# Ten stages in a row on one core: laying each stage's tiles beside those of the stage in front, and asking for its weights and first tiles there

## The chip, the cores and the metric

The kernel runs on one core of a Trainium2 chip. Its program has five instruction streams that wait for each other through semaphores: TensorE (PE), VectorE (DVE), ScalarE (ACT), GpSimd (POOL) and SyncE (SP). SP computes nothing and issues the DMAs. The metric is the device time of one execution in microseconds (us).

## The reference

Four blocks, each as `x = layernorm(x + block(x))`, on 8 x 1024 rows of 256 numbers:

```python
x = _layernorm(x + attention(x, qkv_w, qkv_b, proj_w, proj_b))        # 16 heads of 16
x = _layernorm(x + local_transformer(x, wqkv, q_scale, k_scale, wo, ln_g, ln_b, w1, b1, w2, b2))
x = _layernorm(x + ttt(x, down_w, wq, wk, wv, wo, W1, b1, lr_w, up_w, ...))
x = _layernorm(x + x @ W.T + b + (x @ V_r.T) @ C.T)
```

The second block has two layers of windowed attention (8 heads of 64, windows of 128 rows) and of a gated feed-forward layer, `a * gelu(g)` with `a, g = split(layernorm(h) @ w1 + b1)`, 682 hidden columns in each half. The third is a scan of 64 steps over chunks of 16 tokens, in which each head's 128x128 weight is updated at every step.

## The kernel before

`model` (L2508) calls ten stages one behind the other, each a function of its own:

- `attn_project` (prefix pj, L91): q, k, v of 16 chunks of 512 rows, q and k split into bfloat16 parts; results to DRAM (`parts`, `values`).
- `attn_core` (co, L236): scores, softmax and values of 32 items (8 sequences, 4 groups of heads); `heads` and `recips` to DRAM.
- `attn_close` (cl, L574): 16 chunks; `share_out` (PE, L662) needs a chunk's `heads` and `recips`, then projection, residual, layernorm.
- `window_attn` (wa0, wa1, L768): 64 tiles of 128 rows; its constants are `w`, `w_out`, `idf`, the rotary tables `tab`, `mask` and `scales`.
- `gated_ffn` (gf0, gf1, L1193): 16 chunks of 512 rows. The layernorm's gain is folded into the weights (`wg`, L1423) and its offset into the bias: `lb_wide` times `w` in 12 groups of 4 matmuls (L1318) into two PSUM tiles in turn, each group read by one VectorE add (L1427) before its tile is used again.
- `ttt_project` (tp, L1514): 16 chunks; eight stores a chunk, to `kq`, `rec` (three of them) and `xq`.
- `ttt_scan` (ts, L1820): 64 steps, tiles in a ring of 4.
- `ttt_close` (tc, L2213): 16 chunks, with the last block of the reference.

A stage is a `Stage` (L23): its SBUF and PSUM tiles and semaphores, and one block with a program for each engine. Within a program, `pipelined` (L54) writes the loop: each step is a function with a lag, the first turns and the last are written out. Between two stages stands what `Stage.__exit__` does:

```python
left = self.stack.__exit__(*what)                    # block ends: every engine drains
self.nc.clear_and_free_semaphores(self.sems)
self.nc.all_engine_barrier()
```

The tiles are given back there, and the next stage takes the same memory. So each stage's SP program begins with its constants and its first tiles, and ends with a wait until its last stores have landed. SP issues all DMAs, in the order of its program; a wait in front of one holds up all behind it. POOL's program begins with clears (constants such as `power`, `zero`, rows of ones).

Of the kernel before, what the change touches and what calls it, by code (L numbers as in the profile page):

```python
# [1 line left out]

# [20 lines left out]
class Stage:  # L23
# [3 lines left out]
    def __init__(self, nc, name):  # L27
        self.nc, self.name, self.stack, self.sems = nc, name, ExitStack(), []

    def __enter__(self):  # L30
        self.stack.__enter__()
        return self

    def __exit__(self, *what):
        left = self.stack.__exit__(*what)
        self.nc.clear_and_free_semaphores(self.sems)
        self.nc.all_engine_barrier()  # L37
        return left

    def sb(self, name, shape, dt=F32):  # L40
        return self.stack.enter_context(self.nc.sbuf_tensor(f"{self.name}_{name}", list(shape), dt))
# [8 lines left out]
    def block(self):  # L50
        return self.stack.enter_context(self.nc.Block())

# [38 lines left out]
def attn_project(nc, xT, wqkvT, qkv_b_col, vb_row, parts, values):  # L91

    with Stage(nc, "pj") as st:
        w = st.sb("w", [P, DC, 3 * D])
        bcol = st.sb("bcol", [P, 4])
        vb = st.sb("vb", [P, D])
        x = [st.sb(f"x{i}", [P, DC, CH]) for i in range(2)]
        full = st.sb("full", [P, 4, CH])
        rest = st.sb("rest", [P, 4, CH])
        split = [st.sb(f"split{i}", [P, 3, 4, CH], BF16) for i in range(2)]  # L100
        v = [st.sb(f"v{i}", [P, TPC, HA, 2 * EA]) for i in range(2)]
        pqk = [st.ps(f"pqk{m}", [P, CH]) for m in range(4)]
        pv = [st.ps(f"pv{j}", [P, 2, D]) for j in range(2)]
        w_in = st.sem("w_in")
        x_in = [st.sem(f"x_in{i}") for i in range(2)]
        x_free = st.sem("x_free")
        qk_mm = st.sem("qk_mm")
        v_mm = st.sem("v_mm")
        biased = st.sem("biased")
        part1 = st.sem("part1")  # L110
        dve = st.sem("dve")
        v_done = st.sem("v_done")
        ones_set = st.sem("ones_set")
        passed = st.sem("passed")
        stored = [st.sem(f"stored{i}") for i in range(2)]
# [3 lines left out]
        def _(sp):  # L119
            sp.dma_start(w[:], wqkvT.rearrange("(c p) n -> p c n", p=P)).then_inc(w_in, 16)  # L120
            sp.dma_start(bcol[:], qkv_b_col).then_inc(w_in, 16)
            sp.dma_start(vb[:], vb_row.to_broadcast([P, D])).then_inc(w_in, 16)
# [22 lines left out]
            pipelined(sp, NC, [(load, 0), (store, 1)])  # L145
# [29 lines left out]
        @blk.scalar  # L175
        def _(act):
            act.sem_inc(biased, 4)
            act.wait_ge(w_in, 48)

            def bias(t, k, p):  # L180
                for m in range(4):
                    act.wait_ge(qk_mm, t * 4 + m + 1)
                    act.wait_ge(dve, t * 12 + m * 3 + 1)
                    act.wait_ge(part1, t * 4 + m + 1)
                    act.activation(full[:, m], pqk[m][:], ACT.Identity, bias=bcol[:, m:m + 1]).then_inc(biased, 1)

            pipelined(act, NC, [(bias, 0)])

        @blk.gpsimd
        def _(pool):  # L190
            for p in range(2):
                pool.memset(v[p][:, :, :, EA:], 1.0).then_inc(ones_set, 1)
            pool.sem_inc(part1, 4)
# [40 lines left out]


def attn_core(nc, parts, values, ident, heads_out, recips_out):  # L236
# [38 lines left out]
    with Stage(nc, "co") as st:  # L275
        q1 = [st.sb(f"q1_{i}", [P, 4, L], BF16) for i in range(2)]
        k1 = [st.sb(f"k1_{i}", [P, 4, L], BF16) for i in range(2)]
        q2 = [st.sb(f"q2_{i}", [P, 4, L], BF16) for i in range(2)]
        k2 = [st.sb(f"k2_{i}", [P, 4, L], BF16) for i in range(2)]
        v = [st.sb(f"v{i}", [P, KT, P]) for i in range(2)]  # L280
        probs = [st.sb(f"probs{i}", [P, 4, CH]) for i in range(4)]
        neg_max = [st.sb(f"neg_max{i}", [P, 4 * KT]) for i in range(2)]
        left = st.sb("left", [P, 4 * KT])
        least = st.sb("least", [P, 4 * KT])
        shift = st.sb("shift", [P, SHIFT_ROWS, 4 * KT], BF16)
        shift_t = [st.sb(f"shift_t{i}", [SHIFT_ROWS * 4 * KT, P], BF16) for i in range(2)]
        idb = st.sb("idb", [P, P], BF16)
        idf = st.sb("idf", [P, P])
        o_sb = [st.sb(f"o_sb{i}", [P, CH]) for i in range(2)]
        total = [st.sb(f"total{i}", [P, EA]) for i in range(2)]  # L290
        recip = [st.sb(f"recip{i}", [P, EA]) for i in range(2)]
# [4 lines left out]

        const_in = st.sem("const_in")
        idb_done = st.sem("idb_done")
        ones_set = st.sem("ones_set")
        in1 = [st.sem(f"in1_{i}") for i in range(2)]  # L300
        in2 = [st.sem(f"in2_{i}") for i in range(2)]
        shift_in = [st.sem(f"shift_in{i}") for i in range(2)]
        row_mm = st.sem("row_mm")
        maxed = st.sem("maxed")
        dve = st.sem("dve")
        shift_mm = st.sem("shift_mm")
        col_mm = st.sem("col_mm")
        col_read = st.sem("col_read")
        v_mm = st.sem("v_mm")
        o_read = st.sem("o_read")  # L310
        stored = [st.sem(f"stored{i}") for i in range(2)]
        gathered = [st.sem(f"gathered{i}") for i in range(2)]
        recip_done = st.sem("recip_done")
        recip_out = [st.sem(f"recip_out{i}") for i in range(2)]
        passed = st.sem("passed")
# [3 lines left out]
        def _(sp):  # L319
            sp.dma_start(idf[:], ident).then_inc(const_in, 16)  # L320

            def load_stack(dst, which, part_of, t, sem):

                for g, part in enumerate(part_of):
                    src = parts[part, which].rearrange("b m r n -> (b m r) n")[bass.ds(t * 4 * EA, 4 * EA), :]
                    sp.dma_start(dst[EA * g:EA * (g + 1)], src.rearrange("(h e) n -> e h n", e=EA)).then_inc(sem, 16)

            def load1(t, k, p):
                sp.wait_ge(row_mm, t * UNITS + UNITS)
                sp.sem_inc(passed, 1)  # L330
                load_stack(q1[p], 0, Q_PART, t, in1[p])
                load_stack(k1[p], 1, K_PART, t, in1[p])

            def load2(t, k, p):
                sp.wait_ge(v_mm, t * TURNS + V_CREDIT - TURNS)
                sp.sem_inc(passed, 1)
                load_stack(q2[p], 0, Q_PART, t, in2[p])
                load_stack(k2[p], 1, K_PART, t, in2[p])
                sp.dma_start(v[p][:], values.rearrange("b g n c -> (b g n) c")[bass.ds(t * L, L), :].rearrange("(a r) n -> r a n", r=P)
                             ).then_inc(in2[p], 16)  # L340
# [39 lines left out]
            load1(0, 0, 0)  # L380
            load1(1, 0, 1)
            load2(0, 0, 0)
# [110 lines left out]
        def _(pool):  # L493
            for p in range(2):
                pool.memset(k2[p][ROWS:K2], 1.0).then_inc(ones_set, 1)
                pool.sem_inc(stored[p], 64)

# [72 lines left out]


# [3 lines left out]
def attn_close(nc, x, heads, recips, proj_wT, proj_b_row, ident, x1):  # L575

    with Stage(nc, "cl") as st:
# [2036 lines left out]
```

## Time and profile before

| | |
|---|---|
| median of three executions | 6207.98 us (6207.89 to 6217.70) |
| the profiled execution | 6212.15 us |
| its span, first to last instruction | 6210.3 us |
| mean granted TensorE clock | 0.96 of full speed |
| busy: PE, DVE, ACT, POOL | 91%, 63%, 51%, 31% of the span |
| DMA | 511.25 MB, 82 GB/s over the span |

Busy time is summed over the whole span; the ten stages have different limits, so it says little of any one of them. The page's 40 slices are 155 us each and show stages, not what lies between them. For that the trace is asked for windows: in a row of that view stand the window, its length, and for each engine its busy time and number of instructions.

### The profile page before, as it was taken

The page shows a single profiled execution, that of the slowest core. Times are in us where ns is not written, and L with a number is a line of the kernel's source. Part 1 is how long each engine was busy: PE and PEld are TensorE (multiplying, and loading weights), DVE is VectorE, ACT ScalarE, POOL GpSimd, SP SyncE. Part 2 cuts the span into 40 slices and gives each one's busy share as a digit, 9 for nine tenths or more (in the row PEclk, how much of TensorE's full clock was granted, in tenths as well). Part 3 has the DMA queues.
Part 4 walks back from the last instruction along what each step waited for, and adds up shares of the span by engine and source line. Part 5 has one row for each costly group of instructions (what it writes and reads, how often), then busy time and mean ns, then how long its engine had stood idle before and what let it go on. Part 6 is the DMA issues. An engine that isn't in the chain of part 4 may idle for free. (4 is left out here: it accounts for less than half of the span.)

```text
span 6210.3 us, 122351 instructions
## 1 busy us (share of the span) xinstructions
PE 5638.2 (91%) x34096; PEld 3167.9 (51%) x34096; DVE 3910.7 (63%) x9492; ACT 3158.6 (51%) x7319; POOL 1919.5 (31%) x2131
## 2 busy tenths in 40 slices
PE   8799999999986999998999799999899989788577
PEld 4222222222224666665555466666555556566466
DVE  6788888888835666665222366666433334488687
ACT  2177777777753666664111366666411112266566
POOL 2100000000014666665011266666412100066454
PEclk9799999999998999998999899999899999899888
DMA  7755665566524100001111100000212127655332
GB/s 228 160 78 78 85 89 83 78 85 87 85 74 144 31 30 27 30 30 56 48 51 37 42 30 28 30 30 28 73 56 66 47 91 241 208 165 163 122 98 78
DMA packets 536092, 511.25 MB, mean 82 GB/s; under 512 B 79228, under 2 KB 440368, under 8 KB 535984
## 3 DMA queue, kind: packets, MB, share of 16 engines
q1 hardware_dynamic: 535984, 509.95, 34.3%
q8 instruction: 50, 0.82, 0.1%
q14 instruction: 58, 0.48, 0.0%
HBM read 331.67 MB, written 176.78 MB: 82 GB/s over the span
## 5 line engine op out<-in xcount | busy, mean ns | idle before, releaser
L509 DVE TENSOR_REDUCE co_neg_max<-co_row_ps 128x1 f32<-128x1024 f32 x1024 | 1218.7, 1217 | 257.8 <-PE co_row_ps L405 255.7
L478 ACT ACTIVATE co_probs<-co_col_ps 128x512 f32<-128x512 f32 x2048 | 1117.8, 598 | 419.8 <-PE co_col_ps L422 393.3
L422 PE MATMUL co_col_ps<-co_q,co_k 99*128 99x512 bf16 x2048 | 706.5, 382 | 9.4 <-ACT co_probs L478 6.6
L1090 POOL TENSOR_TENSOR wa_probs<-wa_probs,wa_recip 128x512 f32<-128x512 f32 x512 | 521.4, 1039 | 465.8 <-DVE wa_recip L1131 465.8
L405 PE MATMUL co_row_ps<-co_k,co_q 96*128 96x512 bf16 x2048 | 632.6, 391 | 33.1 <-DMA co_k<-qk_parts 26.3
L1119 DVE CUSTOM_DVE_ANT_0 wa_sim<-wa_s_ps,wa_mask 128x256 f32<-128x256 f32 x1024 | 375.7, 414 | 405.7 <-PE wa_s_ps L950 386.4
L1011 ACT ACTIVATE wa_probs<-wa_sim,wa_low 128x256 f32<-128x256 f32 x1024 | 511.0, 501 | 196.5 <-DVE wa_low L1119 196.5
L431 PE MATMUL co_o_ps<-co_probs,co_v 128*32 128x512 f32 x4096 | 545.5, 604 | 57.5 <-DVE co_o_sb L534 54.1
L1364 ACT ACTIVATE gf_ge<-gf_g_ps,gf_bias 128x512 f32<-128x512 f32 x192 | 131.8, 686 | 825.2 <-PE gf_g_ps L1338 825.2
L422 PEld LDWEIGHTS co_col_ps<-co_q,co_k 99*128 99x128 bf16 x2048 | 195.3, 96 | 656.4 <-ACT co_probs L478 431.1
L695 POOL MEMSET cl_zero<- 8x256 f32 x1 | 0.3, 301 | 1595.7 <-POOLq L37 1595.7
L919 PE MATMUL wa_qk_ps<-wa_w,wa_hT 128*128 128x512 f32 x1024 | 481.9, 614 | 1.0 <-ACT wa_hT L1000 1.0
L1073 POOL TENSOR_TENSOR wa_inv<-wa_ssq,wa_power 128x8 f32<-128x8 f32 x256 | 418.9, 1636 | 139.5 <-DVE wa_ssq L1158 125.9
L1031 ACT COPY wa_pT<-wa_p_ps 128x512 f32<-128x512 f32 x512 | 274.8, 589 | 322.2 <-PE wa_p_ps L964 322.2
L1338 PE MATMUL gf_g_ps<-gf_hT,gf_wg 128*128 128x512 f32 (+1 forms) x768 | 367.2, 601 | 22.5 <-DVE gf_hg L1458 21.2
L1458 DVE SCALAR_TENSOR_TENSOR gf_hg<-gf_a_ps,gf_bias,gf_ge 128x512 f32<-128x512 f32 x192 | 142.6, 749 | 386.2 <-PE gf_a_ps L1338 385.0
L1338 PE MATMUL gf_a_ps<-gf_hT,gf_wg 128*128 128x512 f32 (+1 forms) x768 | 361.5, 593 | 0.0
L1349 PE MATMUL gf_y_ps<-gf_v,gf_hg 128*128 128x256 f32 x1536 | 339.9, 381 | 2.5 <-DVE gf_hg L1458 2.0
L405 PEld LDWEIGHTS co_row_ps<-co_k,co_q 96*128 96x128 bf16 x2048 | 197.8, 99 | 239.5 <-DVE co_neg_max L509 47.6
L1349 PEld LDWEIGHTS gf_y_ps<-gf_v,gf_hg 128*128 128x128 f32 x1536 | 289.2, 190 | 48.4 <-issue 6.8
L919 PEld LDWEIGHTS wa_qk_ps<-wa_w,wa_hT 128*128 128x128 f32 x1024 | 187.0, 193 | 232.8 <-issue 230.9
L1078 POOL TENSOR_TENSOR wa_unit<-wa_turned,wa_inv 128x512 f32<-128x512 f32 x256 | 266.9, 1043 | 114.6 <-POOL wa_inv L1073 113.0
(226 smaller groups left out, 9851.5 us busy)
## 6 DMA issues: line engine op xcount, KB each, us to landing
co_q<-qk_parts SPq DMA_DIRECT2D x384, 128.0 KB, 9.7
co_k<-qk_parts SPq DMA_DIRECT2D x384, 128.0 KB, 12.6
ts_rc<-rec SPq DMA_DIRECT2D x63, 641.0 KB, 4.1
qk_parts<-pj_split SPq DMA_DIRECT2D x96, 256.0 KB, 2.8
rec<-tp_recs SPq DMA_DIRECT2D x16, 1028.0 KB, 5.6
values<-pj_v SPq DMA_DIRECT2D x64, 256.0 KB, 3.5
co_v<-values SPq DMA_DIRECT2D x32, 512.0 KB, 14.9
wa_xr<-x SPq DMA_DIRECT2D x128, 128.0 KB, 2.0
```

Source lines behind the costliest of these rows:

```text
L405: mm = pe.matmul(row_ps[u % 2][:, half], q1[p][0:ROWS, h, qt * P:(qt + 1) * P], k1[p][0:ROWS, h, half * CH:(half + 1) * CH], start=True, s ...
L422: pe.matmul(col_ps[pos % 3][:], k2[p][0:K2, h, kt * P:(kt + 1) * P], q2[p][0:K2, h, qc * CH:(qc + 1) * CH], start=True, stop=True).then_in ...
L431: mm = pe.matmul(o_ps[32 * h:32 * h + 32, :], v[p][:, kt, 32 * h:32 * h + 32], probs[m % 4][:, h], start=(kt == 0), stop=(kt == KT - 1))
L478: act.activation(probs[m % 4][:, h], col_ps[place(m, h) % 3][:], ACT.Exp, scale=float(EA) ** -0.5).then_inc(col_read, 1)
L509: ve.tensor_reduce(neg_max[p][:, u:u + 1], row_ps[u % 2][:].rearrange("r a n -> r (a n)"), AXX, ALU.max, negate=True).then_inc(maxed, 1)
L919: mm = pe.matmul(qk_ps[i][:], hT[p][:, c], w[:, c, i * INNER:(i + 1) * INNER], start=(c == 0), stop=(c == DC - 1))
L1011: act.activation(probs[p][:, h], sim[:, h], ACT.Exp, bias=low[:, h:h + 1], scale=-1.0, accum_out=total[:, h:h + 1]).then_inc(exped, 1)
L1073: pool.tensor_tensor(inv[:, i], ssq[:, i], power[:], ALU.pow).then_inc(inv_done[i], 1)
L1090: pool.tensor_tensor(part, part, recip[:, 2 * g:2 * g + 2].rearrange("r (h e) -> r h e", e=1).to_broadcast([P, 2, 2 * WIN]), ALU.mult).the ...
L1119: ve.tensor_tensor_reduce(out=sim[:, h], in0=s_ps[j][:, g % 2], in1=mask[p][:], scale=-1.0, scalar=3e38, op0=ALU.add, op1=ALU.min, accum_o ...
L1338: mm = pe.matmul(bank[0:M_ROWS[m], :], wg[:, c, lo:lo + M_ROWS[m]], hT[p][:, c], start=(c == 0), stop=(c == DC - 1))
L1349: mm = pe.matmul(y_ps[j][:, a], hg[:, m, lo:lo + P], v[:, m], start=(m == 0), stop=(m == MT - 1))
```

## The change

1. `Stage` gets a `side`, left and right in turn, and its tiles are taken from that end of SBUF, so that those of a stage and of the next live side by side. PSUM is still taken when a stage runs. `__exit__` becomes `close`, with the same drain, clear of semaphores and barrier.
2. Each stage function now returns a `Job` with `run`, `clear`, `constants` and `first`, and `run(after)` calls those of the next job within its own programs: `clear` at the start of POOL's, `constants` on SP at the second turn of the loop (in `attn_core` after the loads of item 1, in the scan at step 4), `first` at the end.
3. `first` stands where the stage's stores are issued but not all waited for: on SP, in `attn_close` and `window_attn` before the waits for the last stores, in `gated_ffn` between the two, in `ttt_project` and the scan behind the loop. In `attn_core` it is on SP before the last store of `recips`. In `attn_project` it is on ACT, behind its last bias add.
4. `attn_core` loads the second stack of item 0 before the first stack of item 1. `attn_close` loads its x tiles 0 and 1 with the constants, and `heads` and `recips` of tiles 0 and 1 in `first`.
5. `ttt_project` waits for each of its results before its own store, where it waited for all six and then issued all eight.
6. `gated_ffn` keeps all 12 bias sums in two PSUM banks at once (columns 64 apart); VectorE adds them in 4 instructions instead of 12, and folds the weights behind measuring chunk 0 instead of before. PE waits for the adds and for `wg` at the first hidden product.

```diff
-    def __exit__(self, *what):
-        left = self.stack.__exit__(*what)
+    def close(self):
+        self.stack.close()
         self.nc.clear_and_free_semaphores(self.sems)
         self.nc.all_engine_barrier()
-        return left
...
+class Job:
+    stage: Stage
+    run: Callable
+    clear: Callable = nothing
+    constants: Callable = nothing
+    first: Callable = nothing
...
+    job = makers[0]("left")
+    for n, make in enumerate(makers[1:] + [lambda side: Job(None, None)]):
+        following = make(("right", "left")[n % 2])
+        job.run(following)
+        job.stage.close()
+        job = following
```

In `attn_close` (SP's program; the other stages are alike):

```diff
+    def first(eng):
+        for t in range(2):
+            load_h(eng, t, 0, t)
...
             def load(t, k, p):
+                if isinstance(t, int) and t < 2:
+                    if t == 1:
+                        after.constants(sp)
+                    return
                 sp.wait_ge(hT_done, t * DC + DC)
...
             pipelined(sp, NC, [(load, 0), (store, 4)])
             sp.wait_ge(zeros_out, 16)
+            after.first(sp)
             for p in range(2):
                 sp.wait_ge(stored[p], 16 * NC // 2 + 16)
```

In `ttt_project` the store, and in `gated_ffn` VectorE's new `fold`:

```diff
+                for done, count in ((u_done, t * 4 + 4), (lr_out, t + 2), (ct_done, t * 4 + 6)):
+                    sp.wait_ge(done, count)
...
+                sp.wait_ge(tk_done, t * 4 + 8)
...
+                sp.wait_ge(tq_done, t * 2 + 4)
...
+            def fold(t, k, p):
+                if not (isinstance(t, int) and t == 0):
+                    return
+                for c in range(DC):
+                    ve.tensor_scalar(wg[:, c], w[:, c], lg[:, c:c + 1], None, ALU.mult).then_inc(wg_done, 1)
+                for half in range(2):
...
+                    ve.wait_ge(bias_mm, at + 1)
+                    sums = a_ps[half][:, 0:64 * MT].rearrange("r (m n) -> r m n", m=MT)[:, :, 0]
+                    ve.tensor_tensor(bias[:, part], sums[:, 0:MT - 1], b1[:, part], ALU.add).then_inc(bias_done, 1)
...
-            steps = [(measure, 0), (gate(range(0, 3)), 1), (normalise, 0), (gate(range(3, MT)), 1), (add, 1)]
+            steps = [(measure, 0), (fold, 0), (gate(range(0, 3)), 1), (normalise, 0), (gate(range(3, MT)), 1), (add, 1)]
```

SP's order where `attn_core` ends and `attn_close` begins, before (a row is one instruction of the program, or several alike with their count):

```order
L357 DMA heads<-co_o_sb 16x512 x4
L362 DMA recips<-co_recip 128x16
L35 UNCONDITIONAL_BRANCH
L619 UNCONDITIONAL_BRANCH
L621 DMA cl_w<-proj_wT 128x2x256
L622 DMA cl_bias<-proj_b_row 128x256
L623 DMA cl_idf<-ident 128x128
L625 DMA x<-cl_zero 8x256
L632 DMA cl_recip<-recips 4x512 x4
L634 DMA cl_h<-heads 128x2x512
L638 DMA cl_xr<-x 128x4x256
```

and now:

```order
L400 DMA heads<-co_o_sb 16x512 x4
L669 DMA cl_recip<-recips 4x512 x4
L671 DMA cl_h<-heads 128x2x512
L669 DMA cl_recip<-recips 4x512 x4
L671 DMA cl_h<-heads 128x2x512
L405 DMA recips<-co_recip 128x16
L46 UNCONDITIONAL_BRANCH
L695 UNCONDITIONAL_BRANCH
L918 DMA wa_idf<-ident 128x128
L920 DMA wa_w<-wqkv 128x1536 x2
L922 DMA wa_tab<-rope 128x8x64 x4
```

with, behind the rest of `window_attn`'s constants:

```order
L931 DMA wa_mask<-masks 128x256
L932 DMA wa_w_out<-wo 128x4x256
L934 DMA x<-wa_zero 8x256
L669 DMA cl_recip<-recips 4x512 x4
L671 DMA cl_h<-heads 128x2x512
L675 DMA cl_xr<-x 128x4x256
```

`attn_close`'s constants have gone into `attn_core`. Its loads of `heads` and `recips` for two tiles now stand ahead of `attn_core`'s last store of `recips`, and all of `window_attn`'s constants ahead of the loads for its third tile.

VectorE's order where `gated_ffn` begins, before:

```order
L1420 COPY gf_lb_wide<-gf_lb 128x128
L1423 TENSOR_SCALAR gf_wg<-gf_w,gf_lg 128x1364 x2
L1427 TENSOR_TENSOR gf_bias<-gf_a_ps,gf_b 128x1 x5
L1427 TENSOR_TENSOR gf_bias<-gf_a_ps,gf_b 42x1
L1427 TENSOR_TENSOR gf_bias<-gf_a_ps,gf_b 128x1 x5
L1427 TENSOR_TENSOR gf_bias<-gf_a_ps,gf_b 42x1
L1435 BN_STATS gf_stats<-gf_x 128x6 x4
L1440 BN_AGGR gf_mv<-gf_stats 128x2 x4
```

and now:

```order
L1523 COPY gf_lb_wide<-gf_lb 128x128
L1546 BN_STATS gf_stats<-gf_x 128x6 x4
L1551 BN_AGGR gf_mv<-gf_stats 128x2 x4
L1553 TENSOR_SCALAR gf_var<-gf_mv 128x4
L1530 TENSOR_SCALAR gf_wg<-gf_w,gf_lg 128x1364 x2
L1537 TENSOR_TENSOR gf_bias<-gf_a_ps,gf_b 128x5
L1538 TENSOR_TENSOR gf_bias<-gf_a_ps,gf_b 42x1
```

The measuring of chunk 0 (`gf_stats`, `gf_mv`, `gf_var`) has moved in front of the folding and of the adds.

## Rows read from the trace of the kernel before

**Rows 1.** Windows, from each stage's first DMA issue to its first computing instruction.

```profile
core 0: us, PE busy (x) PEld busy (x) DVE busy (x) ACT busy (x) POOL busy (x), PEclk, DMA share, GB/s
217.69:231.85 14.16, 0.00 (x1) 0.03 (x2) 1.73 (x1) 0.00 (x0) 7.04 (x2) 0.50 0.98 136
1820.20:1827.75 7.55, 0.00 (x0) 0.03 (x1) 0.28 (x1) 0.00 (x0) 0.34 (x2) 0.50 0.64 184
1944.03:1961.77 17.74, 0.00 (x0) 0.00 (x0) 0.00 (x1) 0.00 (x0) 1.26 (x4) 0.50 0.83 213
2915.36:2926.31 10.95, 0.00 (x0) 0.00 (x0) 0.00 (x1) 0.00 (x0) 1.05 (x4) 0.56 0.82 258
3471.04:3489.01 17.97, 0.00 (x0) 0.00 (x0) 0.00 (x0) 0.00 (x0) 1.26 (x4) 0.50 0.81 211
4445.81:4456.50 10.69, 0.00 (x0) 0.00 (x0) 0.00 (x0) 0.00 (x0) 1.05 (x4) 0.50 0.83 254
5033.96:5045.98 12.02, 0.00 (x0) 0.00 (x0) 0.00 (x1) 0.00 (x0) 0.00 (x0) 0.50 0.50 148
5395.74:5405.46 9.72, 0.00 (x0) 0.00 (x0) 0.00 (x0) 0.00 (x0) 3.75 (x8) 0.50 0.45 96
5833.63:5844.35 10.72, 0.00 (x0) 0.00 (x0) 0.00 (x1) 0.00 (x0) 0.60 (x3) 0.50 0.69 188
```

**Rows 2.** Windows, from a stage's last computing instruction to the next one's first issue.

```profile
208.20:217.69 9.49, 0.00 (x0) 0.00 (x0) 0.00 (x0) 0.00 (x0) 0.00 (x0) 0.59 0.87 268
...
5380.70:5395.74 15.04, 0.00 (x0) 0.00 (x0) 0.00 (x0) 0.00 (x0) 0.00 (x0) 0.51 0.84 280
...
sum 48.46, PE 0.00 PEld 0.00 DVE 0.00 ACT 0.00 POOL 0.00; mean PE 0.00 PEld 0.00 DVE 0.00 ACT 0.00 POOL 0.00
```

**Rows 3.** Windows of whole stages: attn_close, window_attn, ttt_project, ttt_scan.

```profile
1824.00:1940.00 116.00, 97.43 (x320) 62.56 (x320) 73.00 (x225) 33.07 (x64) 53.49 (x32) 0.88 0.68 215
1962.00:2912.00 950.00, 932.06 (x6016) 621.70 (x6016) 635.12 (x1925) 602.21 (x1664) 600.95 (x512) 0.99 0.09 28
...
5046.00:5380.00 334.00, 326.71 (x1536) 223.59 (x1536) 161.84 (x349) 81.33 (x145) 0.00 (x0) 0.98 0.66 213
5406.00:5830.00 424.00, 340.28 (x6884) 270.95 (x6884) 342.41 (x1538) 277.56 (x898) 268.63 (x765) 0.99 0.49 157
```

**Rows 4.** Timeline of SP at the end of attn_project.

```profile
start us, us, engine line op out<-in xcount [idle before <-releaser]
207.03 3.48 SPq L136 DMA_DIRECT2D qk_parts<-pj_split  x6
```

**Rows 5.** Timeline of ACT there.

```profile
202.31 0.69 ACT L185 ACTIVATE pj_full<-pj_pqk,pj_bcol 128x512 f32<-128x512 f32 x1 [1.03 <-PE pj_pqk L159]
```

**Rows 6.** Timeline of SP from attn_core into attn_close.

```profile
1817.72 0.35 SPq L362 DMA_DIRECT2D recips<-co_recip  x1
...
1833.65 0.39 SPq L634 DMA_DIRECT2D cl_h<-heads  x1
```

**Rows 7.** Timeline of PE in attn_close, the third tile.

```profile
1840.05 1.98 PE L662 MATMUL cl_share_ps<-cl_recip,cl_spread 16*128 16x512 f32 x4
```

**Rows 8.** Timeline of SP where window_attn begins, first and last of 17 constants.

```profile
1944.03 0.83 SPq L853 DMA_DIRECT2D wa_w<-wqkv  x2
...
1957.62 0.33 SPq L867 DMA_DIRECT2D x<-wa_zero  x1
```

**Rows 9.** Timeline of PE where gated_ffn begins.

```profile
2926.68 10.12 PE L1318 MATMUL gf_a_ps<-gf_lb_wide,gf_w 128*128 128x64 f32 x48 [14.77 <-DVE gf_lb_wide L1420]
```

**Rows 10.** Timeline of DVE there.

```profile
2937.02 1.40 DVE L1435 BATCH_NORM_STATS2 gf_stats<-gf_x 128x6 f32<-128x256 f32 x4
...
2940.41 2.42 DVE L1448 TENSOR_SCALAR gf_xn<-gf_x,gf_mv,gf_rstd 128x256 f32<-128x256 f32 x1 [1.23 <-POOL gf_rstd L1392]
```

**Rows 11.** Timeline of SP at the end of ttt_project, first and last store.

```profile
5380.75 2.29 SPq L1606 DMA_DIRECT2D kq<-tp_kqT  x4
...
5386.34 1.34 SPq L1614 DMA_DIRECT2D xq<-tp_tq  x1
```

**Rows 12.** Windows behind two seams, gated_ffn's start and attn_core's.

```profile
2916.60:2950.80 34.20, 16.18 (x61) 12.96 (x62) 10.90 (x37) 2.76 (x4) 6.70 (x5) 0.50 0.52 158
...
209.90:295.20 85.30, 54.10 (x109) 8.44 (x109) 61.61 (x56) 3.03 (x6) 7.04 (x2) 0.50 0.79 121
```

More of the change, by code:

```diff
@@ L187, in _ @@
             pipelined(act, NC, [(bias, 0)])
+            after.first(act)
         @blk.gpsimd
@@ L192, in _ @@
                 pool.memset(v[p][:, :, :, EA:], 1.0).then_inc(ones_set, 1)
+            pool.wait_ge(ones_set, 2)
+            after.clear(pool)
             pool.sem_inc(part1, 4)
@@ L273, in reads_before @@
         return t * READS + (0, 1, -1)[pos]
[L275 to L291, printed above, removed]
+    st = Stage(nc, "co", side)
@@ L647, in _ @@
             sp.wait_ge(zeros_out, 16)
+            after.first(sp)
             for p in range(2):
@@ L752, in _ @@
             pipelined(ve, NC, [(divide, 0), (add, 1), (moments, 1), (offsets, 2)])
+    return Job(st, run, clear, constants, first)
 HB, EB = 8, 64
@@ L802, in window_attn, with first, run @@
+    def first(eng):
+        for t in range(2):
+            load_x(eng, t, 0, t)
+    def run(after):
         ty_ps = st.ps("ty_ps", [P, 2, D])
@@ L892, in _ @@
             sp.wait_ge(zeros_out, 16)
+            after.first(sp)
             for p in range(2):
@@ L1184, in _ @@
                                (invert(0), 1), (soften(2), 1), (soften(3), 1), (copy_k, 0)])
+    return Job(st, run, clear, constants, first)
 HID = int(D * 4 * 2 / 3)
@@ L1496, in _ @@
             pipelined(ve, NC, steps)
+    return Job(st, run, clear, constants, first)
 HC, EC = 2, D // 2
@@ new lines, in ttt_project @@
+    st = Stage(nc, "tp", side)
+    wd = st.sb("wd", [P, DC, D])
+    wkq = st.sb("wkq", [P, DC, 2 * D])
+    wvs = st.sb("wvs", [P, DC, D])
+    wu = st.sb("wu", [P, DC, D + HC])
+    db = st.sb("db", [P, DC])
+    gain = st.sb("gain", [P, D])
+    shift = st.sb("shift", [P, D])
+    bias = st.sb("bias", [P, D + HC])
+    idx = st.sb("idx", [P, TM])
+    inv_pos = st.sb("inv_pos", [P, TM])
+    last = st.sb("last", [P, 1])
+    half = st.sb("half", [P, SQ])
+    mask = st.sb("mask", [P, P])
+    coef = st.sb("coef", [P, HC * P])
@@ L1544, in ttt_project, with first, run @@
+    def first(eng):
+        load_x(eng, 0, 0)
+    def run(after):
         recs = [st.sb(f"recs{i}", [P, TPC, REC]) for i in range(2)]
@@ L1926, in store, with next_rec @@
+            def next_rec(t, k, p):
+                if outside(t) or early(t, RING):
+                    return
+                for h in range(HC):
+                    sp.wait_ge(w_mm[h], t - RING + 1)
+                    sp.sem_inc(passed, 1)
+                load_rec(sp, t, p)
+                if early(t, RING + 1):
+                    after.constants(sp)
             def store(t, k, p):
@@ L2064, in _ @@
                 pool.sem_inc(stored[p], 16)
[L2065 to L2071 removed]
+            after.clear(pool)
             def root(h):
@@ L2200, in _ @@
                                (at(gradient, 0), 1), (at(scaled, 1), 1)], peel=1, lead=LEAD, unroll=RING)
+    return Job(st, run, clear, constants, first)
 RANK = 32
@@ new lines, in ttt_close @@
+    st = Stage(nc, "tc", side)
+    w = [None] + [st.sb(f"w{i}", [P, DC, D]) for i in (1, 2, 3)]
+    raw = [st.sb(f"raw{i}", [P, DC, D]) for i in range(2)]
+    col = st.sb("col", [P, 4, DC])
+    wide = st.sb("wide", [P, 2, DC, P])
+    bias = [st.sb(f"bias{i}", [P, D]) for i in range(3)]
+    gain = st.sb("gain", [P, D])
+    vt = st.sb("vt", [P, D])
+    ct = st.sb("ct", [P, D])
+    idf = st.sb("idf", [P, P])
+    power = st.sb("power", [P, TPC * HC])
+    z_in_sb = [st.sb(f"z{i}", [P, TPC, D]) for i in range(2)]
@@ L2505, in _ @@
             pipelined(ve, NC, [(f(i), NORM_LAG[i]) for f, i in order])
+    return Job(st, run, clear, constants, first)
 def model(nc, d, y):
```

1125 lines of the change are left out of this document (598 added, 527 removed).

## Prediction

> **What bounds the kernel now.** I read the 40 slices of the page first. TensorE is busy 91% of the span; its slices dip where the core's softmax sets the pace and where stages meet, and ten stages have nine such seams. So I read the windows view at the seams. A seam has two halves. The first runs from the last computing instruction of a stage to the first DMA issue of the next: last stores, drain, barrier. The nine halves are 48.46 us together [rows 2]. The second half runs from that issue to the first computing instruction: weights, tables and first tiles are asked for and waited for. These nine windows show no matmul, next to no VectorE and ScalarE work, and a granted clock of about 0.50 [rows 1], the lower of TensorE's two levels (1.2 of 2.4 GHz); their lengths add to 111.52 us. This second half is what the change can remove. Third come the stages that would have to take in the issues: which of them have idle time on SP and on the DMA engines. window_attn keeps TensorE busy 932.06 of 950 us with a DMA share of 0.09, ttt_project 326.71 of 334 with 0.66; attn_close is busy 97.43 of 116 with 0.68 and the scan 340.28 of 424 with 0.49 [rows 3]. Issues in window_attn should be hidden, those in attn_close are doubtful.
>
> **The change, seam by seam.** All sums are made against the profiled execution of 6212.15 us, which is 4.2 us above the median of the three runs, 6207.98; the gain is taken off the median. Drain, semaphore clear and barrier stay, so I take the first half of a seam as unchanged but for two seams. In the second half an engine still has to begin: I leave 0.3 us for that at each of the seven seams priced in full below, 2.1 us (an estimate: about one DMA issue, 0.33 to 0.39 us in [rows 6, 8]). POOL's clears, up to 7.04 us in these windows [rows 1], move into the stage ahead and cost nothing there, POOL being idle for over a third of it at the fullest host [rows 3]; without that cover they would come back one by one.
>
> *Project to core, -6.* ScalarE now issues the twelve loads of tile 0 behind its last bias add, which ends at 203.0 [rows 5]. SP's stores of the last chunk go out from 207.03 on [rows 4], and the barrier waits for them. If the loads cost nothing the gain is the whole window, 14.16 less 0.6 for what is left, 13.5 [rows 1]. But those loads alone hold the DMA engines at a share of 0.98 at 136 GB/s in that window [rows 1], and the stores hold them at 0.87 and 268 GB/s in the one before [rows 2]. If the two add up, the stores land that much later, with some 2.8 us won: the loads fill some 11.4 of those 14.16 us, 0.95 us each (an estimate: the window less about 2.8 us until the first load moves). I take -6, nearer to adding up, since both windows are nearly full; the gain above the low end is the DMA time left idle between ScalarE's last add and SP's first store. The Trainium skill's page "DMA: Bandwidth & Descriptors", section "Issuing engines are not separate DMA queues", says that DMAs started by different engines run on the same 16 DMA engines and interleave, so that issuing from several saves issue time alone; by it the term would be the low end, -2.8, and the two shares of rows 1 and 2 lean to its side. No run here shows both streams at once.
>
> *Core to close, and close itself, +6.* Here SP gets ten issues (heads and recips of tiles 0 and 1) **ahead of** the last store of recips, which went out at 1817.72 and has to land before the barrier [rows 6]. At about 0.35 us an issue [rows 6, 8] ten are some 3.5 us, and two loads of heads are in the DMA queues in front of the store's landing: the barrier falls near 1825.5 instead of 1820.2, and the first matmul at 1826.5 instead of 1827.75 [rows 1]: 1 us won. Then attn_close is the host of window_attn's constants, at its second turn. These are the 17 issues from 1944.03 to 1957.95 in the seam of before, 13.9 us of SP [rows 8]. What is queued behind them on SP is the heads load of tile 2, and TensorE waits for that: before, it was issued at 1833.65 and its first matmul ran at 1840.05, 6.4 us later [rows 6, 7]. Now the load cannot be issued before 1825.5 + 13.9 + 1.7 = 1841, so tile 2 runs at about 1846 to 1847: +6 to +7 against before. At best (SP gets to it early and the tiles catch up later, as the stage's TensorE is 84% busy) it is -1, at worst the whole 13.9 us are paid. I take +6.
>
> *Close to window_attn, -17.7, and gated_ffn to window_attn, -18.0.* The whole second halves, 17.74 and 17.97 us [rows 1]: constants long there, the first x tiles asked for before the stage's last stores are waited for. For the second seam gated_ffn is the host, for gated_ffn window_attn is. I cost the host at nothing: SP in window_attn has one turn per 14.8 us (950 us over 64 tiles) [rows 3], in gated_ffn a longer one, of four tiles at once, and both load two turns ahead. Without that cover each seam would give back 7 to 14 us once.
>
> *window_attn to gated_ffn, -14.3 and -14.1.* The second halves are 10.95 and 10.69 us [rows 1]. In addition the order within gated_ffn changes: the 48 bias matmuls hold TensorE 10.12 us [rows 9], and VectorE measured tile 0 only behind the last bias add, at 2937.02, to normalise at 2940.41 [rows 10]. Now it measures beside those matmuls: 3.39 us less. The matmuls themselves are as many; twelve adds are now four, which saves nothing on TensorE's path, as the adds lay beside its groups. The folding of the weights moves behind measuring, also beside the matmuls.
>
> *gated_ffn to ttt_project, -12.0; scan to ttt_close, -10.7* [rows 1]. The hosts, gated_ffn and the scan, load two turns and four steps ahead. Core takes in attn_close's few constants near its start, project core's one.
>
> *ttt_project to scan, -14.7.* The second half is 9.72 us [rows 1]. The first half is the longest of all, 15.04 us at 280 GB/s [rows 2], because all stores of the last tile waited for its last result: issued 5380.75 to 5387.68 [rows 11], although most were ready. tq, the last to be ready, is written where that half begins, at 5380.7. With the stores split, only xq's own 1.34 us follow: SP is done at 5382.0, 5.7 us earlier. If the DMA engines stay the limit (share 0.84) nothing is won; I take 5, as they waited for SP in that stretch. The scan's first loads now lie behind these stores and ahead of the barrier, which can eat the rest.
>
> The sum: -6 + 6 - 17.7 - 18.0 - 14.3 - 14.1 - 12.0 - 10.7 - 14.7 = -101.5, plus 2.1 for the starts: -99.4. From 6207.98 that is **6108 us** (1.6%).
>
> **The rivals.**
> *The hosts pay.* The constants' issues hold up loads that are needed, and the two prefetches into full DMA engines win nothing: attn_close pays its whole 13.9 (+8), project to core nothing (+6), the split stores nothing (+5), the scan, which hosts ttt_close's constants at a share of 0.49, some 7 us: 6108 + 26 = 6134. For it: attn_close's DMA share of 0.68 and its wait for heads; against: the long stages are nearly empty of DMA.
> *The clock stays up.* After the seam at 2912 TensorE runs at 0.50 for 34.2 us and is busy in 16.18 of them [rows 12]. If the shorter pauses no longer bring the clock down at the two such seams, about 8 us each come on top: 6092. Against: the other seams are at 0.50 already when the second half begins [rows 1], and the first half stays.
> *The other side: slow starts.* Each stage now begins from a cold clock with work at once, and in core such a start stayed at 0.50 for 85.3 us with TensorE busy 54.10 of them [rows 12], against 34.2 in gated_ffn. If the eight other stages took as long, 51 us more at half clock, each costing half, are 8 x 25.5 = 204 us: 6312. It decides from 25 us more a stage on. Against: core's own start was held back by VectorE, and the long stages keep TensorE at 98% busy, as gated_ffn does when its clock comes back.
>
> **How the numbers follow.** Forecast 0.72, hosts 0.14, clock 0.10, slow starts 0.04. The forecast's own range is 6096 to 6122: the ends of the project term (+3 and -7), of the split stores (+5 and -1) and of attn_close (+8 and -7) on it, not all at once. The range 6082 to 6132 also takes in the clock case and the nearer half of the hosts' case; left out are 0.04, 0.07 and some 0.05 beyond. A measurement here can tell about 0.2%, 12 us. Only slow starts end above: faster 0.95, same 0.01, slower 0.04.
>
> **What would show it.** In the profile after: windows between a stage's first half and its first matmul of 1 to 2 us at the seven seams that I price in full; TensorE's wait for heads at the third tile of attn_close, some 8 us long, with SP issuing window_attn's tables just before; the last store of recips behind two heads loads, and landing near 1824; the last stores of project landing later than 216, as co_q loads run beside them; xq's store issued within 2 us of tq. I am wrong if attn_close shows no such wait, if window_attn or the scan shows waits for DMA at its second turn, if a first half has grown by more than 3 us at another seam, or if the granted clock stays at 0.50 for much over 40 us behind a seam.

## The result and the profile after

The changed kernel takes 6130.37 us (median of four executions, 6126.62 to 6132.49) against 6209.72 for the kernel before, measured beside it: a ratio of 0.9869, 95% interval 0.9852 to 0.9886. That is 79 us less, where 99 were forecast: 22 us above the forecast, and 1.6 us inside the upper end of the range. The profiled execution has a span of 6130.4 us and a mean granted clock of 0.966.

The nine seams are short now. The windows of the changed kernel run from each stage's last computing instruction to the first of the next, so each row here covers both halves of a seam ([rows 1] and [rows 2] have them apart); the columns are those of [rows 1].

```profile
211.88:228.68 16.80, 0.00 (x1) 0.03 (x2) 0.23 (x1) 0.00 (x0) 0.10 (x1) 0.50 0.93 218
1834.16:1844.18 10.02, 0.00 (x0) 0.00 (x0) 0.00 (x1) 0.00 (x0) 0.00 (x0) 0.50 0.41 122
1968.70:1973.20 4.50, 0.00 (x0) 0.00 (x0) 0.00 (x0) 0.00 (x0) 0.07 (x1) 0.50 0.72 218
2924.09:2927.81 3.72, 0.00 (x0) 0.00 (x0) 0.01 (x2) 0.00 (x0) 0.25 (x2) 1.00 0.61 175
3464.51:3469.18 4.67, 0.00 (x0) 0.00 (x0) 0.01 (x2) 0.00 (x0) 0.07 (x1) 0.85 0.56 168
4419.25:4423.34 4.09, 0.00 (x0) 0.00 (x0) 0.00 (x1) 0.00 (x0) 0.00 (x0) 1.00 0.54 160
4989.37:4994.98 5.61, 0.00 (x0) 0.00 (x0) 0.00 (x0) 0.00 (x0) 0.69 (x4) 0.50 0.56 179
5328.02:5336.69 8.67, 0.00 (x0) 0.00 (x0) 0.01 (x2) 0.00 (x0) 0.00 (x0) 0.50 1.01 341
5760.83:5765.50 4.67, 0.00 (x0) 0.00 (x0) 0.00 (x0) 0.00 (x0) 0.00 (x1) 0.50 0.65 194
...
sum 62.75, PE 0.00 PEld 0.03 DVE 0.25 ACT 0.00 POOL 1.18; mean PE 0.00 PEld 0.00 DVE 0.03 ACT 0.00 POOL 0.13
```

62.75 us against 111.52 + 48.46 = 159.98: the seams alone gave 97 us. So the missing time must lie inside the stages. I cut both executions at each stage's last computing instruction (and at attn_core's first matmul) and took the differences:

| from the end of the stage in front to the end of | before | after | difference | forecast |
|---|---|---|---|---|
| attn_project (from the span's start) | 208.1 | 211.9 | +3.8 | 0 |
| attn_core's first matmul | 23.7 | 16.8 | -6.9 | -6 |
| attn_core, from that matmul | 1585.1 | 1605.5 | **+20.3** | 0 |
| attn_close | 123.0 | 134.5 | **+11.5** | +6 |
| window_attn, first layer | 972.3 | 955.4 | -17.0 | -17.4 |
| gated_ffn, first layer | 554.6 | 540.4 | -14.1 | -14.0 |
| window_attn, second layer | 975.9 | 954.7 | -21.1 | -17.7 |
| gated_ffn, second layer | 587.1 | 570.1 | -17.0 | -13.8 |
| ttt_project | 350.7 | 338.7 | -12.1 | -11.7 |
| ttt_scan | 450.0 | 432.8 | -17.2 | -14.4 |
| ttt_close | 373.3 | 362.9 | -10.4 | -10.4 |
| sum | | | -80.2 | -99.4 |

(The forecasts have the 0.3 us of a start taken off.) attn_project's +3.8 is scatter: its end lay between 206.5 and 211.9 us in the ten profiles of changed kernels taken for this study, with nothing altered in it but the issuer of twelve loads, and at 208.1 and 211.3 us in two profiles with its code of before.

attn_core's +20.3 is the surprise: its steady loop is the same code. Two views show where it goes. The first is the waits of ScalarE between 500 and 1500 us in the changed kernel (what waited for what, us in all, times, longest); the second line has no counterpart before:

```profile
ACT co_probs L522 <- PE co_col_ps L466: 236.8, 325, 2.6
ACT co_probs L522 <- issue: 27.5, 9, 3.2
```

The second is what the instruction queue moved between 232 and 1800 us (packets, MB, share of the DMA engines), in the kernel before:

```profile
q14 instruction: 11, 0.09, 0.0%
```

and in the changed kernel:

```profile
q14 instruction: 75, 0.61, 0.2%
```

The timeline of ScalarE shows one of these waits, at the first exponential of a turn of its loop, where nothing that the profile knows of is waited for:

```profile
719.95 1.25 ACT L522 ACTIVATE co_probs<-co_col_ps 128x512 f32<-128x512 f32 x2 [0.61 <-PE co_col_ps L466]
724.37 3.04 ACT L522 ACTIVATE co_probs<-co_col_ps 128x512 f32<-128x512 f32 x6 [3.17 <-issue]
```

ScalarE's code is fetched anew at each turn of the loop, which it was not before. The change put twelve instructions in front of that loop, the load issues of `attn_core`'s `first`.

The wait itself is only a part of the loss. From one branch of the loop to the next, ScalarE's thirteen turns took 95.57 us each before. Now seven take 96.2 to 96.6 us and six 98.1 to 98.3, 21.4 us more in all. In these six, and in no other, the granted clock falls to 0.50 for 3.4 us, 5 to 6 us behind the branch. So of the 3 us of a wait only 0.9 are lost in the turns without such a fall, and some 10 of the 21.4 us come with the lower clock.

In attn_close the stall that the prediction named is there. SP, then PE, in the changed kernel (columns as in [rows 4]):

```profile
1838.55 0.40 SPq L405 DMA_DIRECT2D recips<-co_recip  x1
1843.95 0.33 SPq L918 DMA_DIRECT2D wa_idf<-ident  x1
...
1845.28 6.50 SPq L922 DMA_DIRECT2D wa_tab<-rope  x4
...
1859.53 0.40 SPq L671 DMA_DIRECT2D cl_h<-heads  x1
```

```profile
1845.70 7.16 PE L733 MATMUL cl_share_ps<-cl_recip,cl_spread 16*128 16x512 f32 x8 [16.19 <-DVE cl_spread L786]
...
1864.80 3.77 PE L733 MATMUL cl_share_ps<-cl_recip,cl_spread 16*128 16x512 f32 x4 [6.39 <-DMA cl_h<-heads]
1868.50 6.29 PE L742 MATMUL cl_y<-cl_w,cl_hT 128*128 128x256 f32 x16
1874.71 1.98 PE L733 MATMUL cl_share_ps<-cl_recip,cl_spread 16*128 16x512 f32 x4
1876.62 3.72 PE L742 MATMUL cl_y<-cl_w,cl_hT 128*128 128x256 f32 x16
```

The third tile's matmuls come 6.4 us late, and then take 3.77 and 6.29 us where the fourth's take 1.98 and 3.72: the granted clock is at 0.50 once more, from 1863.5 us on for 10.2 us.

### The profile page after: what moved, and what is told of

It reads as the page before. It is cut to its first block and busy times, and to the rows that moved or that the text cites. A ratio compares the mean times of both kernels' runs of the same rounds, so it can differ in the third digit from the quotient of the medians.

```text
span 6130.4 us, 122333 instructions
## 1 busy us (share of the span) xinstructions
PE 5653.2 (92%) x34096; PEld 3169.3 (52%) x34096; DVE 3906.1 (64%) x9476; ACT 3158.9 (52%) x7319; POOL 1922.3 (31%) x2131
## 6 DMA issues: line engine op xcount, KB each, us to landing
co_v<-values SPq DMA_DIRECT2D x32, 512.0 KB, 14.5
```

## Experiments

### Where a loop lies in the instruction stream

Two theories for attn_core: its code now lies differently, so that the loop's is fetched again at each turn; or the loads (their order, ScalarE's own queue) delay it. The first run gives the kernel before nothing but twelve more instructions:

```diff
+        pad = st.sem("pad")
...
         def _(act):
+            for _ in range(12):
+                act.sem_inc(pad, 1)
+
             def copy_shift(t, k, p):
```

> The kernel before, with twelve semaphore increments (on a semaphore that nothing waits for) at the head of ScalarE's program of attn_core, as many instructions as the changed kernel's twelve load issues put in front of ScalarE's loop there. The changed kernel's attn_core is 20 us longer from its first row maximum to its end, ScalarE starts most turns of its loop with a gap of 3 us, and the instruction queue moves 76 packets in attn_core against 11. Theory 'place of the code': the loop now straddles one more page of instruction memory, so its code is fetched again at every turn. Then these twelve increments alone do it: about 6228 us, 20 more than before, with some 70 instruction packets in attn_core. Rival 'loads': the new order of the loads, or ScalarE's own DMA queue, delays attn_core; then 6208, no change, and 11 packets.

Measured: 6237.99 us, ratio 1.0039 (1.0025 to 1.0053), against 6214.36 for the kernel before beside it: 24 us more. attn_core from its first matmul took 1607.6 us, 22.4 more, and the instruction queue moved

```profile
q14 instruction: 75, 0.61, 0.2%
```

Twelve instructions that do nothing make the whole loss, with no load moved. The second run adds 64 such increments to the changed kernel, at the same place.

> The changed kernel with 64 semaphore increments at the head of ScalarE's program of attn_core, where ScalarE waits some 60 us for its first scores anyway. Place of the code: 64 instructions further on the loop begins behind a page boundary and needs a page less; the packets fall back to about 11 and attn_core loses its 20 us: about 6110. If it is a matter of the number of instructions in front alone (more is worse), or of the loads, the time stays at 6130 or grows.

Measured: 6107.34 us, ratio 0.9832 (0.9816 to 0.9849). attn_core from its first matmul took 1584.0 us, the time of before, with 11 instruction packets again. Seventy-six instructions more than before do no harm where twelve do. A third run, on the best version by then (below), put 150 in place of the 64:

> As the run of the three edits together (6094), with 150 increments ahead of ScalarE's loop instead of 64. Place of the code, as a matter of page borders: an instruction packet in attn_core is 0.61 MB / 75, some 8 KB. If a page is that large and an instruction 64 bytes, borders are 128 instructions apart, and the loop (311 instructions long) lies on three or four pages depending on where it starts. 12 instructions more than in the kernel before were too many, 76 (12 loads and 64 increments) were good again; 162 is 34 behind 128, so again in the bad part: some 70 packets and 6115. If it is enough to be far from the kernel's start (or if the 64 increments helped by delaying ScalarE), 11 packets and 6094.

Measured: 6139.58 us, 45 more than with 64 (two executions). attn_core took 1628.0 us, and the loss has come back; its size was misjudged, 43 us instead of some 20. ScalarE between 500 and 1500 us:

```profile
ACT co_probs L526 <- PE co_col_ps L467: 237.1, 313, 3.1
ACT co_probs L526 <- issue: 42.0, 14, 3.3
```

Fourteen such waits against nine, with about as many packets, 76: each turn of the loop now has a second wait, of 2.0 to 3.3 us, behind its sixth exponential, 14 instructions into the loop. So the place repeats. The trace shows 296 instructions of ScalarE from one branch of the loop to the next, not the 311 of the expectation. With a page of 128 instructions (packets of 8 KB, 64 bytes each) such a loop lies on three pages if it starts among a page's first 89 instructions (offsets 0 to 88), else on four. +0 good, +12 bad, +76 good and +162 bad all agree if the loop of before starts at an offset between 77 and 88. If the second wait of this run stands at a border, the offset is 80. So the kernel before stood a few instructions from the edge. This offset is worked out from the runs, not read anywhere.

The Trainium skill's page "Runtime: NRT & Kernel Launch", section "Instruction fetch mechanics", says that most engines hold two blocks of 16 KiB (256 instructions each, so 64 bytes an instruction), filled in sequence, and that a taken branch to a target outside of them has to fetch first. The mechanism agrees with these runs, the size does not: the packets here are 8 KB, and by this working the loop stayed resident where it lies on three of them. With borders 256 instructions apart and two such blocks, +0, +12 and +76 would agree too (an offset of 205 to 216), but +162 would have been good.

### The loads of attn_core: who issues them

```diff
             pipelined(sp, NC, [(load, 0), (store, 1), (prepare_next, 0)])
+            after.first(sp)
...
             pipelined(act, NC, [(bias, 0)])
-            after.first(act)
```

> The changed kernel with attn_core's first loads issued by SP behind attn_project's last stores instead of by ScalarE. Two effects. (1) ScalarE's program has its twelve instructions less, so its loop lies as in the kernel before: by 'place of the code' attn_core is back at 11 instruction packets and loses its 20 us. (2) The loads start some 11 us later and no longer run beside the stores. From the end of attn_project to the first row maximum it was 24.8 us before and is 17.8 in the changed kernel; theory 'the two streams share the DMA engines' says that ScalarE's head start is worth only what DMA time lies idle, so that it is within 2 us of 17.8 here as well; rival 'head start': 5 or more us later. About 6110 by the first, 6116 by the second.

Measured: 6116.7 us (two executions). The first effect is as expected: 11 packets, attn_core 1584.1 us. The second is the rival's: from attn_project's end to the first matmul it took 21.9 us, where the kernels with ScalarE's issue took 14.5 to 16.8. Its timelines of SP and of PE:

```profile
215.21 3.58 SPq L353 DMA_DIRECT2D co_q<-qk_parts  x6
218.83 2.77 SPq L353 DMA_DIRECT2D co_k<-qk_parts  x6
```

```profile
231.33 1.01 PE L449 MATMUL co_row_ps<-co_k,co_q 96*128 96x512 bf16 x2 [24.48 <-DMA co_k<-qk_parts]
```

against, in the changed kernel, SP's last stores, held up by ScalarE's loads (3.28 us for the same four where SP issues the loads behind them):

```profile
214.30 8.74 SPq L160 DMA_DIRECT2D values<-pj_v  x4
```

Both streams do share the DMA engines, but the head start of some nine us is worth 5 to 7 of them.

### The host of window_attn's constants, and the late store

```diff
             store(NI - 1, 0, 1)
-            after.first(sp)
             store_recip(NI - 1, 0, 1)
+            after.first(sp)
```

> The changed kernel with attn_core's last store of recips issued before attn_close's first loads of heads and recips, not behind them. Theory 'queued store': the barrier into attn_close falls 9.8 us after attn_core's last computing instruction, against 3.2 before, because the store is issued 3.7 us later and lands behind two loads of heads; put first it falls after about 3.5 us, and attn_close begins 6 us sooner, its first matmul some 2 to 4 us sooner, since its heads must still land. As tile 2 is held by SP's constants, counted from the barrier, the 6 us are kept to the end of attn_close: about 6124. Rival 'same bytes': all must land anyway; first matmul and end of attn_close unchanged, 6130.

Measured: 6126.12 us (two executions). The barrier moved as expected, attn_close's first instruction coming 6.2 us after attn_core's last one instead of 10.0. But from the end of attn_core to the end of attn_close it took 132.5 us against 134.5: 2 of the 4 us were lost again before the third tile, most of them in TensorE's wait, 7.65 us instead of 6.39:

```profile
1856.18 3.77 PE L733 MATMUL cl_share_ps<-cl_recip,cl_spread 16*128 16x512 f32 x4 [7.65 <-DMA cl_h<-heads]
```

SP began the constants 3.9 us earlier, counted from attn_core's end, but took longer over them (7.56 us for the four rotary tables instead of 6.50), and the third tile's heads landed 6.2 us after their issue instead of 5.3. The other run takes the constants from SP, with the same transfers:

```diff
-                    if t == 1:
-                        after.constants(sp)
                     return
...
             act.sem_inc(normed, 2 * TPC)
+            after.constants(act)
```

> The changed kernel with window_attn's constants issued in attn_close by ScalarE at the head of its program (idle there for 50 us) instead of by SP at its second turn; the same transfers, another issuer. Theory 'SP held': tile 2 of attn_close waits 6.4 us for its heads because SP is 14 us at the constants, and then runs at the lower clock, 4.4 us more; with SP free the wait goes and attn_close ends some 11 us sooner: about 6119. Rival 'DMA engines full': the constants' transfers themselves delay the heads; then the wait stays within 2 us of 6.4 and the time at 6130.

Measured: 6120.86 us (6120.81 and 6120.92). attn_close took 125.5 us from attn_core's end, 9.0 less, and the wait is gone, with the constants' transfers beside the tiles. ScalarE and PE there:

```profile
1844.14 6.63 ACTq L921 DMA_DIRECT2D wa_tab<-rope  x4
```

```profile
1844.16 7.16 PE L731 MATMUL cl_share_ps<-cl_recip,cl_spread 16*128 16x512 f32 x8 [16.43 <-DVE cl_spread L785]
1851.25 5.88 PE L740 MATMUL cl_y<-cl_w,cl_hT 128*128 128x256 f32 x16
1857.06 1.98 PE L731 MATMUL cl_share_ps<-cl_recip,cl_spread 16*128 16x512 f32 x4
```

The third tile follows at once, and at full speed (granted clock 1.00): 1.98 us instead of 3.77. It was SP's time, not the DMA engines'.

### Two parts undone

```diff
-            steps = [(measure, 0), (fold, 0), (gate(range(0, 3)), 1), (normalise, 0), (gate(range(3, MT)), 1), (add, 1)]
+            steps = [(fold, 0), (measure, 0), (gate(range(0, 3)), 1), (normalise, 0), (gate(range(3, MT)), 1), (add, 1)]
...
-                sp.wait_ge(kq_done, t * 4 + 4)
-                sp.sem_inc(passed, 1)
+                for done, count in ((kq_done, t * 4 + 4), (u_done, t * 4 + 4), (lr_out, t + 2), (ct_done, t * 4 + 6),
+                                    (tk_done, t * 4 + 8), (tq_done, t * 2 + 4)):
+                    sp.wait_ge(done, count)
+                    sp.sem_inc(passed, 1)
```

(and the later waits of that store taken out).

> The changed kernel with two parts undone that lie in different stages and are read there: gated_ffn folds its weights and adds the bias sums before it measures chunk 0 (as before, but with the sums still in two banks), and ttt_project again waits for all its six results before its eight stores. Theory of the prediction: the first costs 3.4 us at the start of each gated_ffn (from its first VectorE instruction to the first turning matmul 13.1 us now, 16.5 then), the second 5 us between ttt_project's last computing instruction and the scan's first (8.7 us now, about 14 then): 6130 + 12 = 6142. Rivals: TensorE's bias matmuls end last anyway, 0 for the first; the DMA engines end last anyway, 0 for the second.

Measured: 6147.97 us (two executions), 18 more than the changed kernel. TensorE in gated_ffn, changed kernel, then undone:

```profile
2929.05 10.12 PE L1425 MATMUL gf_a_ps<-gf_lb_wide,gf_w 128*128 128x64 f32 x48 [5.42 <-DVE gf_lb_wide L1523]
2940.90 1.97 PE L1433 MATMUL gf_turn<-gf_idf,gf_xn 128*128 128x128 f32 x8 [1.73 <-DVE gf_xn L1559]
```

```profile
2925.34 10.13 PE L1425 MATMUL gf_a_ps<-gf_lb_wide,gf_w 128*128 128x64 f32 x48 [5.42 <-DVE gf_lb_wide L1523]
2942.56 1.97 PE L1433 MATMUL gf_turn<-gf_idf,gf_xn 128*128 128x128 f32 x8 [7.09 <-DVE gf_xn L1559]
```

These rows are of the first layer. TensorE waits 7.09 us behind its sums instead of 1.73, and the stage is 4.2 us longer; in the second layer it waits 9.24 us instead of 1.73, and the stage is 7.6 us longer. The scan begins 16.22 us after ttt_project's last instruction, not 8.66:

```profile
5350.73 0.42 DVE L2268 TENSOR_TENSOR ts_gain<-ts_gain 128x256 f32<-128x256 f32 x1 [16.22 <-PEq L48]
```

Both parts are worth more than their terms, 7.6 us for the split stores against 5. In gated_ffn it is not the measuring alone that moved: VectorE's four instructions that normalise chunk 0 take 1.38 us in the changed kernel, in both layers, and 3.39 and 5.54 us in this run (3.39 and 5.48 in the kernel before). There they run beside POOL's adds of the residual, one in the first layer and two in the second, which in the changed kernel are done by then. That POOL's adds slow them is what the rows suggest; no run parts the two.

### Put together

Three edits of the above on the changed kernel: the 64 increments, the store of recips first, the constants on ScalarE.

> The changed kernel with three of the edits of the first runs together: 64 increments ahead of ScalarE's loop in attn_core, the last store of recips ahead of attn_close's loads, and window_attn's constants issued by ScalarE in attn_close. If they add: 22 us of attn_core, 9 of the host's stall and 2 to 4 of the barrier, 6130 - 34 = 6096. With SP free behind the barrier the earlier barrier should now count more than the 2 us that it brought alone. If the stall and the late store share a cause, some 6100.

Measured: 6094.35 us, ratio 0.9806 (0.979 to 0.9822). They add: 36.0 us less than the changed kernel, where the three alone gave 23.0, 4.3 and 9.5. attn_close takes 121.2 us from attn_core's end, 13.3 less, where the two edits alone gave 2.0 and 9.0; but it took up to 122.9 us in the three later profiles with these edits, so whether the earlier barrier counts for more with SP free behind it is not settled.

One edit more: ScalarE issues the scan's first loads, in ttt_project.

```diff
             pipelined(sp, NC, [(load, 0), (store, 3)])
-            after.first(sp)
...
             pipelined(act, NC, [(copy_x, 0), (copy_kq, 1), (sigmoid, 0), (rates, 1)])
+            after.first(act)
```

> As the run before (three edits together), and the scan's first eight loads issued by ScalarE at the end of its program of ttt_project instead of by SP behind the last store. In the changed kernel SP is 6.9 us at these issues (5328.7 to 5335.6) after its last store, and the barrier comes at once behind them. Theory 'SP's issues end the stage': the gap before the scan falls from 8.5 to some 5 us: 3 to 4 us under the run before. Rival 'the last stores land then': unchanged, or longer, as the loads now run beside the stores.

Measured: 6098.13 us, ratio 0.9814 (0.9797 to 0.983), 4 us worse. The rival holds, and costs: with the scan's loads beside the last stores, the scan's first instruction came 13.88 us after ttt_project's last one, against 8.50 without the edit. From 5280 to 5290 us the DMA engines' share was 0.98 instead of 0.63, and SP's last store took 2.24 us to issue instead of 0.58.

```profile
5303.31 0.42 DVE L2276 TENSOR_TENSOR ts_gain<-ts_gain 128x256 f32<-128x256 f32 x1 [13.88 <-PEq L48]
```

Last, on the three edits, gated_ffn's first chunk turned between the halves of the bias sums:

```diff
+            for i in range(MT):
+                bias_sum(i)
+            turn(0, 0, 0, True)
+            for i in range(MT, AG):
+                bias_sum(i)
             pipelined(pe, NC, [(hidden, 1), (turn, 0), (project, 1)])
...
-            steps = [(measure, 0), (fold, 0), (gate(range(0, 3)), 1), (normalise, 0), (gate(range(3, MT)), 1), (add, 1)]
+            steps = [(measure, 0), (gate(range(0, 3)), 1), (normalise, 0), (fold, 0), (gate(range(3, MT)), 1), (add, 1)]
```

> The three edits together, and in gated_ffn chunk 0 turned between the two halves of the bias sums: VectorE normalises before it folds the weights and adds the sums, TensorE turns chunk 0 behind the sixth of twelve groups, ScalarE waits for the bias only before the first gelu. In the changed kernel the first hidden product comes 15.9 us after gated_ffn's first instruction: ten us of bias sums, then normalising, turning, copying. With the turn inside the ten us it should come after some 13.3: 2.4 us less in each of the two, 6094 - 5 = 6089. If the lower clock behind the seam lasts longer for it, nothing.

Measured: 6088.74 us (five executions), ratio 0.98 (0.9786 to 0.9813): 126 us under the kernel before, the best of all. gated_ffn is 2.4 and 2.6 us shorter than without the edit:

```profile
2889.37 5.08 PE L1428 MATMUL gf_a_ps<-gf_lb_wide,gf_w 128*128 128x64 f32 x24 [5.39 <-DVE gf_lb_wide L1534]
2895.55 1.97 PE L1438 MATMUL gf_turn<-gf_idf,gf_xn 128*128 128x128 f32 x8 [1.10 <-DVE gf_xn L1570]
2897.31 4.95 PE L1428 MATMUL gf_a_ps<-gf_lb_wide,gf_w 128*128 128x64 f32 x24
2902.57 3.50 PE L1450 MATMUL gf_g_ps<-gf_hT,gf_wg 128*128 128x512 f32 x4 [0.31 <-DVE gf_bias L1549]
```

## Why the prediction was right, and where it was not

- **The total.** The time lies in the range, but not for a reason that the range was left open for: attn_core's 20.3 us stand in no term and no rival. Together with 5.5 us too little for attn_close and 3.8 us of scatter in attn_project that makes 29.6 us too much, against some 10 gained beyond the terms elsewhere. That the rest stayed inside is in part luck.
- **The seams.** The terms read from [rows 1] held: the four from attn_close to window_attn, window_attn to gated_ffn (first layer), gated_ffn to ttt_project and scan to ttt_close within 0.5 us of the forecast, the second window_attn and gated_ffn 3 us better. The hosts window_attn, gated_ffn, ttt_project and the scan paid nothing that shows: the rival "hosts pay" came true in attn_close alone, and the time it gave, 6134, was nearly met for another reason.
- **Project to core, -6**, was -6.9. Its reasoning was half right: the streams share the DMA engines (SP's stores held to 8.74 us, against 3.28 with SP's issue), and still 5 to 7 us are won over issuing late, above the low end of 2.8. The Trainium skill's rule ("DMA: Bandwidth & Descriptors", "Issuing engines are not separate DMA queues") agrees with both: the sharing is seen in that row, and what was saved is about the time that SP spends on these twelve issues in that run, 3.58 + 2.77 us. The prediction had taken the rule's price as 2.8 us, the time that the DMA engines would stand idle, where it is the issue time.
- **Core to close and close itself, +6**, was +11.5. The place and the mechanism were right: the run with the constants on ScalarE removed the wait. Two sizes were off. The barrier fell 9.8 us behind attn_core's end against 3.2 before, 6.6 later where 5.3 were priced. And the price left out that TensorE, idle for the 6.39 us of the wait, went on at the lower clock: its next twenty matmuls took 3.77 + 6.29 us instead of 1.98 + 3.72, 4.4 more.
- **The split stores, 5**, were worth 7.6, which covers most of the 2.8 us by which the scan's term was beaten. **Measuring beside the sums, 3.39**, was worth 4.2 and 7.6 by the run that undid both. It was read on the first layer and taken for both, and it left out the normalising, which also became shorter, by 2.0 us in the first layer and by 4.1 in the second. TensorE's wait before it turns chunk 0 fell from 7.26 and 9.38 us to 1.73. That covers most of the 3 us by which the second gated_ffn beat its term. The extra 3 us of window_attn's second layer lie along the whole stage and not at its seam; their cause stays open.
- **The step that failed** is "Drain, semaphore clear and barrier stay" taken together with the list of what moves. It counted each load issue by its time on the queue, and not as an instruction ahead of another stage's loop on the same engine. Those twelve instructions cost 20 us in a loop whose code the change doesn't touch, more than the 6.9 us that they win. Without that loss (the run with 64 increments) the changed kernel takes 6107.34 us, 107 less than the kernel before beside it, where 99 were forecast: near, with attn_close still dearer than priced and the other stages better.
- **The clock.** Behind the two seams into gated_ffn it came back somewhat earlier, as the rival had it in part: counted from the stage's first instruction, the stretch at 0.50 ended after 21.1 us instead of 24.4 in the first layer, and after 20.7 instead of 26.8 in the second. "Slow starts" did not come: outside of attn_core, where it was 78.5 us (85.3 before), no stretch at 0.50 was longer than 23.9 us.

## What to carry to other kernels

An instruction added to an engine's stream moves all loops behind it: where an edit is free by its times and a far stage slows down evenly, compare the packets of the instruction queue and the waits put down to "issue" at the loop's first instruction, and try a few empty instructions in front of it. The packets tell that a loop is fetched, not what that costs: 75 and 76 of them went with 20 and 43 us. A prefetch is hidden by the idle time of the queue that issues it, not by that of the engines that compute: a short stage that feeds itself through SP pays for another's constants, and an idle engine can issue them. Loads issued beside the last stores of a stage may delay the barrier: 5 us lost in ttt_project, 5 to 7 won in attn_project.

## What was not expected of the hardware

A loop of 296 instructions ran without any fetching at one place in ScalarE's stream. Twelve instructions further on it ran with 64 packets more (8 KB each) and some 3 us of waiting at the start of each turn, and cost 20 to 22 us over attn_core, about half of it with a fall of the granted clock behind the wait. At 162 further on it waited twice a turn and lost 43 us.
